# Fused two-layer attention network: an earlier-ordered first prologue, and the mixture's weighted sum moved into the second attention

**Profiler page.** The page is one execution under the profiler, slowest core; times in us unless marked ns, Lnnn a source line. Parts: engine busy times, 40 slices in busy tenths (PEclk is TensorE's granted clock), DMA queues, the critical chain, the costliest instruction groups (busy, mean ns, idle before and its releaser), DMA issues. The chain is left out here.

```text
span 1179.3 us, 23952 instructions
## 1 busy us (share of the span) xinstructions
PE 919.6 (78%) x9014; PEld 705.2 (60%) x9014; DVE 773.6 (66%) x1505; ACT 751.8 (64%) x1259; POOL 651.6 (55%) x563
## 2 busy tenths in 40 slices
PE   5687899999999999974408999807788989961575
PEld 4455686767676777763307999705466767750343
DVE  4668777878787776745383444365477786638776
ACT  3367888788878878932423444304699888924675
POOL 2367767676776676732575555203387777813221
PEclk9989999999999999976658999957899999975899
DMA  9459998999899889952532222154399899942001
GB/s 263 165 101 167 153 153 153 162 172 163 147 167 168 144 147 156 168 90 74 179 107 72 77 77 74 48 171 160 72 163 188 152 163 173 168 82 97 5 31 37
DMA packets 434239, 153.56 MB, mean 130 GB/s; under 512 B 407088, under 2 KB 424688, under 8 KB 434096
## 3 DMA queue, kind: packets, MB, share of 16 engines
q1 hardware_dynamic: 430384, 141.82, 62.3%
q0 software_dynamic: 3744, 10.23, 2.8%
HBM read 38.62 MB, written 12.71 MB: 44 GB/s over the span
## 5 line engine op out<-in xcount | busy, mean ns | idle before, releaser
L443 POOL TENSOR_TENSOR A_PHL<-A_pr,A_PHL 128x508 f16<-128x508 f32 x256 | 295.1, 1159 | 139.1 <-ACT A_pr L709 138.4
L708 ACT ACTIVATE A_PHL<-A_ps,A_negmax 128x508 f16<-128x508 f32 x256 | 179.7, 702 | 18.0 <-DVE A_negmax L922 16.1
L443 POOL TENSOR_TENSOR C_PHL<-C_pr,C_PHL 128x512 f16<-128x512 f32 x128 | 148.1, 1165 | 66.6 <-ACT C_pr L709 66.1
L709 ACT ACTIVATE A_pr<-A_ps,A_negmax 128x508 f32<-128x508 f32 x256 | 181.6, 709 | 0.0
L922 DVE TENSOR_REDUCE A_negmax<-A_ps 128x2 f32<-128x1016 f32 x128 | 154.2, 1204 | 0.0
L564 PE MATMUL A_ps<-A_K,A_Q 64*128 64x512 f32 x768 | 124.6, 429 | 13.0 <-ACT A_pr L709 7.5
L582 PE MATMUL A_ps<-A_VH,A_PT 128*128 128x65 bf16 (+1 forms) x1024 | 109.1, 197 | 20.9 <-DMA A_PT<-A_PHL 20.4
L582 PEld LDWEIGHTS A_ps<-A_VH,A_PT 128*128 128x128 f16 (+1 forms) x1024 | 93.4, 98 | 49.6 <-DMA A_PT<-A_PHL 33.0
L583 PE MATMUL A_ps<-A_VL,A_PT 128*128 128x64 f16 (+1 forms) x1024 | 108.2, 193 | 0.0
L584 PE MATMUL A_ps<-A_VH,A_PT 128*128 128x65 bf16 (+1 forms) x1024 | 107.9, 194 | 0.0
L922 DVE TENSOR_REDUCE C_negmax<-C_ps 128x2 f32<-128x1024 f32 x64 | 78.3, 1223 | 38.0 <-PE C_ps L564 37.8
(11 more groups left out here) (340 smaller groups left out, 2757.7 us busy)
## 6 DMA issues: line engine op xcount, KB each, us to landing
A_PT<-A_PHL SPq DMA_TRANSPOSE x256, 3.4
M_rin<-in_L_ffn_w_in SPq DMA_DIRECT2D x8, 512.0 KB, 3.6
M_rout<-in_L_ffn_w_out SPq DMA_DIRECT2D x8, 512.0 KB, 4.1
M_WINh<-M_parts SPq DMA_DIRECT2D x32, 128.0 KB, 2.7
ct_split<-A_CT SPq DMA_DIRECT2D x4, 768.0 KB, 3.9
C_CT<-ct_split SPq DMA_DIRECT2D x4, 768.0 KB, 8.7
M_rows<-M_xn SPq DMA_DIRECT2D x4, 512.0 KB, 5.2
out<-X SPq DMA_DIRECT2D x16, 128.0 KB, 1.7
```

What stands on the lines that cost most here:

```text
L443: pool.tensor_tensor(PHL[:, e % PRING, 1, 0:KEYS], pr[:, e % RING, 0:KEYS], PHL[:, e % PRING, 0, 0:KEYS], ALU.subtract).then_inc(pl_ready. ...
L708: a.activation(PHL[:, e % PRING, 0, 0:KEYS], o, ACT.Exp, bias=nm[:, n % 4, h:h + 1])
L709: a.activation(pr[:, e % RING, 0:KEYS], o, ACT.Exp, bias=nm[:, n % 4, h:h + 1]).then_inc(p_ready.sem, 1)
```

**Timings so far.**

| | before |
|---|---|
| time, median of 3 (lowest, highest) | 1185.25 us (1184.38, 1185.33) |
| profiled execution: its own time, its span | 1181.46 us, 1179.3 us |
| busy: PE, DVE, ACT, POOL | 919.6, 773.6, 751.8, 651.6 us |

**Reference program.**

```python
x = x + xattn0(layernorm(x), ctx, ...)     # x (4,512,256), ctx (4,512,192), 16 heads of 64, LoRA of rank 32 on q,k,v,o,
                                           # 508 keys plus 4 image keys with a softmax of their own
x = x + ffn0(layernorm(x), ...)            # mixture: 8 experts 256->512->256, top 2 of 8 per token
x = x + xattn1(layernorm(x), ctx, ...)     # 8 heads of 64, 512 keys
x = x + ffn1(layernorm(x), ...)            # quantized gated FFN, 256->1024->256

# xattn
q, k, v = x @ Wq, ctx @ Wk, ctx @ Wv       # layer 0: W + down @ up * alpha / 32
out = softmax(q k^T / 8) v @ Wo + b
# mixture
gates = zeros.at[top_idx].set(top_vals)    # softmax of gelu(x @ wg1 + bg1) @ wg2, top 2
y = einsum('ne,end->nd', gates, gelu(x @ w_in[e]) @ w_out[e])
```

**Modification.** In A, the pieces of k and o that need only the small factors (`up`) are loaded and split before the q weights are merged. The o weights get a buffer of their own (`late`, in two of the four tiles that later hold transposed probabilities), so that their load waits for nothing of the k weights. The context of the second batch is loaded, split and stored inside the loop, as the later batches' is.

M ends with its last scatter issued: the reload and the additions are gone from it. Its scatters no longer wait for the one before; rows of `parts` that belong to no token get an area of their own for each tile, so that no two scatters write the same row. The scatter waits stay in `copy_y`, which reuses one of three source buffers.

C loads the parts by batch (two DMAs of 512 KB each), waits for the scatters' semaphores before the first, and adds them on VectorE: batch 0 in the prologue between the lows of V, batch 1 two additions per step in steps 0 to 3, batches 2 and 3 one per step in steps 8 to 15 of the batch two before. Layernorm statistics go by batch of four tiles: batch 0 in the prologue, the others in steps 4 to 6 of the batch before, with a reciprocal square root on VectorE in place of the table function on ScalarE. The last four V jobs come after the first x.

```diff
 # attention: order of jobs in C
-    v_jobs = ... else [("v", b, kt) for b in range(B) for kt in range(QT)]
+    v_jobs = ... else [("v", b, kt) for b in range(B - 1) for kt in range(QT)]
+    if not ipa:
+        first = first[:2] + [("v", B - 1, 0), ("v", B - 1, 1)] + first[2:] + [("v", B - 1, 2), ("v", B - 1, 3)]
 # sync, A
+                load_up("k")
+                load_up("o")
                 sp.dma_start(WJ, w["v_ipa"]).then_inc(ipa_v_loaded.sem, 16)
                 weight("q")
                 sp.dma_start(X[:, 0:QT, :], x_in[:, 0:QT, :]).then_inc(x_loaded.sem, 16)
-                load_up("k")
                 weight("k")
-                load_up("o")
                 weight("o")
-                load_craw(1)
 ...
                 store_ct(0)
-                store_ct(1)
+                load_craw(1)
 # sync, C
                 weight("v")
+                load_ct(0)
                 weight("k")
-                for b in range(B):
-                    load_ct(b)
+                load_ct(1)
+                for s, n in routed["stored"]:
+                    sp.wait_ge(s, n)
+                load_parts(0)
                 weight("q")
+                load_ct(2)
+                load_ct(3)
                 weight("o")
                 sp.dma_start(bias[:, :], w["bias"]).then_inc(bias_loaded.sem, 16)
+                wait(sp, mixed, 2)
+                load_parts(1)
 ...
-                if ipa and u == 12 and 1 <= b < B - 1:
+                if ipa and u == 12 and b + 1 < B:
                     store_ct(b + 1)
+                if not ipa and u == 4 and b + 2 < B:
+                    wait(sp, mixed, 2 * (b + 2))
+                    load_parts(b + 2)
 # gpsimd, A
                 lower("k")
-                split_ct(1)
                 lower("o")
 ...
-                if ipa and u == 5 and 1 <= b < B - 1:
+                if ipa and u == 5 and b + 1 < B:
                     split_ct(b + 1)
 # tensor, A
-                for u in v_jobs:
+                for u in v_jobs[:2]:
                     project_v(u[1], u[2])
                 lora("o")
+                for u in v_jobs[2:]:
+                    project_v(u[1], u[2])
 # scalar, A
+                up_high("k")
+                up_high("o")
                 w_high("q")
-                up_high("k")
+                high(v_jobs[0])
                 w_high("k")
-                for u in v_jobs:
+                for u in v_jobs[1:]:
                     high(u)
-                up_high("o")
-                ct_high(1)
 # scalar, C
                 w_high("v")
                 w_high("k")
-                ln_act()
+                for u in v_jobs[:6]:
+                    high(u)
+                for s, n in routed["stored"]:
+                    a.wait_ge(s, n)
                 w_high("q")
-                w_high("o")
-                for u in v_jobs:
+                for u in v_jobs[6:]:
                     high(u)
                 high(first[0])
                 high(first[1])
+                w_high("o")
 # vector, A
+                up_low("k")
+                up_low("o")
                 merge("q")
-                up_low("k")
 ...
                 for u in v_jobs:
                     low(u)
-                up_low("o")
-                low(first[0])
-                low(first[1])
                 merge("o")
+                low(first[0])
+                low(first[1])
 # vector, C
+            def mix(b, first, last):
+                for i in range(first, last):
+                    c, t = i // QT, i % QT
+                    n = b * QT + t
+                    if i == 0:
+                        wait(v, parts_loaded, 32 * (b + 1))
+                    if i == QT:
+                        wait(v, mixed, 2 * b + 1)
+                    add = v.scalar_tensor_tensor(out=X[:, n, :], in0=yc[:, c, t, :], scalar=stats["gate"][:, c, n:n + 1],
+                                                 in1=X[:, n, :], op0=ALU.mult, op1=ALU.add)
+                    if t == QT - 1:
+                        add.then_inc(mixed.sem, 1)
 ...
-                for t in range(TILES):
-                    ln_stat(t)
-                ln_rest()
+                for u in v_jobs[:2]:
+                    low(u)
+                for k in range(4):
+                    mix(0, 2 * k, 2 * k + 2)
+                    low(v_jobs[2 + k])
+                for part in range(3):
+                    normal(0, QT, part)
+                    low(v_jobs[6 + part])
                 normalise_x(0)
-                for u in v_jobs:
+                for u in v_jobs[9:] + first:
                     low(u)
 ...
+                    if not ipa:
+                        u, half = g % U, g % U // 8
+                        if g < 4:
+                            mix(1, 2 * g, 2 * g + 2)
+                        if half and nb + 1 < B:
+                            mix(nb + 1, u - 8, u - 7)
+                        if nb < B and u in (4, 5, 6):
+                            normal(nb * QT, (nb + 1) * QT, u - 4)
 # mixture
-            for k in range(RING):
-                sp.wait_ge(y_stored[k], 16 * len(range(k, NT, RING)))
-            back = ...
-            for t in range(TILES):
-                for c in range(2):
-                    sp.dma_start(yc[:, t, c, :], back[:, t, c, :]).then_inc(yc_loaded[t // QT], 16)
 ...
             def scatter(i):
                 pool.wait_ge(y_copied, i + 1)
-                if i:
-                    pool.wait_ge(y_stored[(i - 1) % RING], 16 * ((i - 1) // RING + 1))
 ...
-            for t in range(TILES):
-                v.wait_ge(yc_loaded[t // QT], 32 * QT)
-                for c in range(2):
-                    ch.link(v.scalar_tensor_tensor(out=X[:, t, :], in0=yc[:, t, c, :], scalar=gate[:, c, t:t + 1],
-                                                   in1=X[:, t, :], op0=ALU.mult, op1=ALU.add))
```

More of the change, by code:

```diff
@@ L105, in layernorm_stats @@
     sem_var, sem_std, sem_chain = stats["ln_sems"]
-    turn = "MCF".index(tag)
+    turn = "MF".index(tag)
     st, mv, ve, sd, rstd, tmp = (stats[k] for k in ("st", "mv", "ve", "sd", "rstd", "tmp"))
@@ L135, in layernorm_stats, with attention @@
     return stat, rest, act
-def attention(nc, tag, X, ident, identb, stats, w, ctx_t, heads, ipa, scratch, x_in=None):
+def attention(nc, tag, X, ident, identb, stats, w, ctx_t, heads, ipa, scratch, x_in=None, routed=None):
     HD = heads * DH
@@ L180, in attention @@
                 plan(t0 + 2 * qt + 3, "y", b, half * QT + qt)
-    v_jobs = [("v", 0, 2 * kt) for kt in range(QT)] if ipa else [("v", b, kt) for b in range(B) for kt in range(QT)]
+    v_jobs = [("v", 0, 2 * kt) for kt in range(QT)] if ipa else [("v", b, kt) for b in range(B - 1) for kt in range(QT)]
     first = [("x", 0, 0), ("x", 0, 1), ("q", 0, 0), ("k", 0, 0)]
+    if not ipa:
+        first = first[:2] + [("v", B - 1, 0), ("v", B - 1, 1)] + first[2:] + [("v", B - 1, 2), ("v", B - 1, 3)]
     jobs = v_jobs + first + [u for s in sorted(at) for u in at[s]]
@@ L230, in attention @@
             PIT = sb("PIT", [DH, N], F32)
+        else:
+            yc = sb("yc", [P, 2, QT, D], F32)
+            lt = [sb(f"lt{k}", [P, TILES], F32) for k in range(3)]
         VH = [sb(f"VH{k}", [P, QT, heads, DH + 1], BF16) for k in range(1 if ipa else B)]
@@ L238, in attention @@
         xflat = xn[:, :, :].rearrange("p t n -> p (t n)")
-        craw = [pr[:, 0:2, :] if b < 2 else xflat.rearrange("p (c n) -> p c n", n=N) for b in range(B)]
+        craw = [pr[:, 0:2, :] if b < 1 else xflat.rearrange("p (c n) -> p c n", n=N) for b in range(B)]
+        if ipa:
+            late = [PT[k][:, :, :, :].rearrange("p h k n -> p (h k n)").bitcast(F32) for k in (0, 2)]
         split_of = {"q": WQ, "k": WK, "v": WV, "o": WO}
@@ L259, in attention @@
                 "p (c b h t) -> p c b h t", c=OC, b=B, h=2)
-        w_loaded = [sem(f"w_{n}_loaded", 16) for n in WNAMES]
+        w_loaded = [sem(f"w_{n}_loaded", 32 if ipa and n == "o" else 16) for n in WNAMES]
         x_loaded = ipa_sem("x_loaded")
+        x_rest = ipa_sem("x_rest")
         bias_loaded = sem("bias_loaded", 16)
@@ L309, in attention @@
         ipa_p = ipa_sem("ipa_p")
+        if not ipa:
+            parts_loaded = sem("parts_loaded", 32 * B)
+            mixed = sem("mixed", 2 * B)
         ln_links = ctx.enter_context(nc.semaphore(f"{tag}_ln_links"))
-        if not ipa:
-            ln_stat, ln_rest, ln_act = layernorm_stats(nc, ctx, tag, X, stats)
         def bank_of(u):
@@ L324, in weight @@
                 k = WNAMES.index(name)
-                if k >= 2:
+                if k >= 2 and not (ipa and name == "o"):
                     wait(sp, w_split, k - 1)
+                if ipa and name == "o":
+                    wait(sp, up_split, 2)
+                    for i in range(2):
+                        sp.dma_start(late[i].rearrange("p (c n) -> p c n", n=D), w[name][:, 4 * i:4 * i + 4, :]).then_inc(w_loaded[k].sem, 16)
+                    return
```

(92 more changed lines are left out.)

14 lines of the change are left out of this document (3 added, 11 removed).

**Outcome.** Faster: a run takes 1.6% less time than it did.

| | before | after |
|---|---|---|
| time, median | 1184.82 us (4 runs) | 1163.85 us (4 runs, 1161.46 to 1168.29) |
| ratio, 95% interval | | 0.9844 [0.9808, 0.9880] |
| profiled execution: its own time, its span | 1181.46, 1179.3 us | 1163.29, 1161.5 us |

A forecast was written before the change was run, and what follows sets the result against it. Four stages run one after another, so time cut from start-ups or gaps comes off almost in full unless attention loops slow. 1185 - 9 (first attention) - 28 - 5 + 7 = 1150 us, range 1137 to 1163 us.

The forecast's parts named there:

- The direction: Whole kernel: faster, with chance 0.96; same 0.02, slower 0.02.
- the largest term: Between mixture and second attention: the stage ends once the last scatter is issued, near 764.5 us, saving 28 us.
- First prologue: Before the first attention's scores: k merge 6 us earlier, o merge and split 4 us more; scores 10.5 us sooner.
- End of the mixture: Stage end after the mixture's last product: over once the last scatter is issued, near 764.5 us, saving 28 us.
- Second attention's start-up: From its start to first scores: fewer statistics but eight additions, 36 us instead of 40.9 us, 5 us saved.
- Its loop: Second attention's loop: 24 us of additions and layernorms on VectorE mostly fit idle time; 7 us charged, reloads included.
- The mixture's loop: Loop of the mixture: scatters without their waits gain nothing there, 0 us.
- The strongest way to a slower kernel: Second attention's 64 steps: delayed maxima and transposes cost 0.7 us each, 45 us, giving about 1188 us; slower 0.02.

**Why the prediction was off by 14 us.**

**The main cause of the 21 us gained** is the end of the mixture. Before, the second attention began 30.5 us after the last result had been copied, behind the last scatters, 32 reloads and 32 chained additions; now it begins 8.4 us after it. That is 22.1 us, read from the traces of the two kernels (no kernel with only this end changed was run), and the second attention's start-up gives 6.2 us more (40.9 to 34.6 us from its first instruction to its first scores). With the first prologue put back as it was, the kernel still had a ratio of 0.9858 [0.9785, 0.9931] to the kernel before, against 0.9844 with it. The loop of the second attention gives 11.0 us back. The direction and the largest term were forecast; three other things were not. By the profiled executions, which lie 18 us apart where the medians lie 21 us apart, the first attention missed its forecast by 11.2 us, the end of the mixture by 5.9 us and the second attention's loop by 4.0 us, and the other stretches came out 3.8 us better.

**First prologue, forecast 10.5 us, worth 3 to 4 us.** (Counted from the q merge, the VectorE operation that adds the small q product to the q weights; the k and o merges do the same for k and o.) The step that failed: "I expect the k merge some 6 us earlier, and 4 us more from the o merge and the split". A VectorE subtraction of small k pieces took 4.76 us because GpSimd was subtracting the q weights. I treated that as a cost of this subtraction, which would vanish when it was done earlier. It is a cost of what VectorE does then between tiles in SBUF: an operation of 4 elements a partition in the layernorm took 4.39 us and ended with GpSimd's. With GpSimd's subtraction put off until the layernorm was done, the same operation took 0.17 us and the k merge came 8.5 us after the q merge instead of 12.7 us. The Trainium skill, page "SBUF — State Buffer", section "Who interferes with whom", says that a VectorE instruction contends with GpSimd for a shared pair of ports when it runs in a 2-port mode, or when it has two SBUF inputs and GpSimd's reads SBUF, and that whoever issues first holds the pair for its whole instruction; the trace agrees (4.39 us beside GpSimd's 4.51 us, both ending at 39.0 us).

The 4 us behind the k merge did not appear either: from k merge to scores it took 22.8 us before and 22.3 us after. I had taken the o merge to leave the chain. But the change puts it on VectorE ahead of the low part of the first transposed x (2.47 us at 51.43 us); TensorE stood idle for 4.17 us until that low part came, and then had a granted clock of 0.50 (1.2 GHz) for part of its first Q and K products, which took 4.0 us instead of 2.8 us. Behind them came the image values (16 small matmuls of TensorE, then a ScalarE copy of 1.87 us), for which the first scores now wait and which I had not followed. This is read from the rows; no kernel with the o merge moved back alone was run.

Between the two profiled executions even the 3 to 4 us are not to be seen (first scores 63.8 and 65.0 us), as the q merge, waiting for its weights, ran 5.3 us later in the second; about 1 us more is given back in the first attention's loop. Eight traces put the q merge at 24.7 to 31.4 us, with the late and the early ones among both orders of loads.

**End of the mixture, forecast 28 us, measured 22.1 us.** The step that failed: "the stage can end once the last scatter is issued, near 764.5 us". The last scatter was issued on time, its issue over at 765.43 us and its data moved by about 766.4 us, but the next stage began at 772.13 us. With the last four scatters left out it began 0.7 us after the last copy instead of 8.4 us: GpSimd holds the change of stage for 6.7 us after its last scatter. What its sequencer executes there is a DRAIN, behind which stands only the change of stage itself: 7.66 us long and over at 771.89 us, where the DRAINs that end the other stages, with no scatter ahead, take 1.15 to 1.26 us. The kernel before has it too (7.64 us, from 766.6 us), behind the reload and the additions, which ran until 792.1 us, so its cost could not be seen in the length of that stage. What the DRAIN waits for in the 5.5 us after the scatter's data have moved stays open.

**Second attention's start-up, forecast 5 us, measured 6.2 us.** That step held: VectorE worked almost without a pause from 784.6 to 801.2 us, on the additions, the statistics and the low parts of V.

**Its loop, forecast +7 us, measured +11.0 us.** The term was too small. I charged additions and statistics together and took most of them to fit VectorE's idle time, by its mean load over 230 us; that stretch ran 33.5 us past the last scores, and in the loop itself VectorE was busy for 139.7 of 198.0 us. The additions nearly do fit: without them the loop went from 209.0 to 206.1 us, for 14.9 us less of VectorE. The statistics don't: without them it went to 199.1 us for 10.5 us less. They stand in three steps in a row, where VectorE has the low parts for the next heads, the reductions and the normalisation of x to do as well; between 935.6 and 945.5 us it was busy for 9.5 of 9.9 us, while TensorE was busy for 5.8 us. One step earlier they still cost most of it (206.8 us). Some 4.6 of the 11.0 us, by my estimate, show as longer matmuls: TensorE was busy for 181.3 us at a mean granted clock of 0.95, against 176.7 us at 0.97 before, for the same work. Reloads were charged in the same term and cost nothing to be seen: the batch without a reload lost 3 us like the others.

**The rest.** The mixture's loop did not move (-0.5 us), as forecast. The last stretch, from the last scores to the end, was 2.1 us shorter; over the other kernels it lay between 145.2 and 150.1 us, and this was not followed. The strongest way to a slower kernel (0.7 us more in each of the 64 steps) did not come: 0.17 us a step were lost on average, in 18 or so of the steps.

**What to carry to other kernels.**

An operation that is long only because another engine holds something it needs is no saving when it is moved: look at what will stand beside the other engine's operation instead, and move that one. Added work is to be weighed against the idle time of the very steps it is put into, not against the loop's mean: 24 additions spread over many steps cost a fifth of their time on VectorE, three parts of statistics in three steps in a row nearly all of theirs. And a chain that ends a stage may hide another that is nearly as long: before its length is counted as won, ask what each other engine still has to finish there, the last instruction of its sequencer included.

**What the runs showed of the hardware.**

- GpSimd's DRAIN at the end of a stage took 7.33 to 7.66 us in eight kernels where indirect DMAs were its last work, and 1.15 to 1.26 us at the ends of the other three stages. In the changed kernel it ended 5.5 us after the last byte had moved. In the six kernels where nothing hid it, the next stage began 8.36 or 8.37 us after the last copy had begun; in the one where it was over before the last copy, 0.70 us after it.
- VectorE operations of 4 elements a partition, 0.16 us alone, took 4.39 us beside a GpSimd subtraction of 4.51 us and 1.0 to 1.1 us in the loop, where GpSimd's subtractions take about 1.2 us. A merge, which has one input from PSUM and one from SBUF, ran beside GpSimd at its usual length (the k merge took 2.35 us, as ever, when it began 0.4 us after a GpSimd subtraction of 4.58 us).
- The first megabytes land at times that differ by several microseconds between executions (the q merge, which needs them, at 25.2 to 31.4 us in six kernels with the same first loads), as much as half a per cent of the time.
- The granted TensorE clock was 1.00 before, and 0.50 (1.2 GHz) shortly after, TensorE had stood idle for some 4 us (4.17 us in the first prologue, then 0.50 from 57 to 59 us; 4.06 us in the second attention's loop, then 0.50 from 944 to 946 us).
